# A third buffer for the diagonals of B, and a ring of five state units in a selective-scan kernel

### What does this kernel compute?

```python
# x: 16 sequences of 512 tokens x 256, float32
x = x + 0.5 * ffn(layernorm(x))      # int4-rounded 256x256 weight, bias, rank-16 addition
h = layernorm(x) * norm_w + norm_b
x_ssm, z = split(h @ Win)            # 512 channels each
u  = silu(causal_conv4(x_ssm) + conv_b)
dt = softplus(u @ dt_w + dt_b)
Bt, Ct = u @ Bp, u @ Cp              # 64 states each
def step(state, inp):                # over the 512 tokens
    state = state * exp(dt_t[:, :, None] * A) + (dt_t * x_t)[:, :, None] * B_t[:, None, :]
    y_t = einsum('bds,bs->bd', state, C_t)
x = x + ((y + u * D) * silu(z)) @ Wout
x = x + 0.5 * ffn(layernorm(x))
```

### What was edited?

Bd gets three buffers, and the request for the Bd of a pair goes out two pairs ahead, still once the pair before the current one has been forced; Cb stays double-buffered, requested one pair ahead as before. H has five units instead of six. The sums of a pair p, p+1 run in TensorE's steps p+2 and p+3 instead of p+3 and p+4. VectorE's multiplications by the gate stand three quarters of a unit earlier.

```diff
-DAR, HR = 2, 6
+DAR, HR = 2, 5
...
-    Bd, Cb = sb("Bd", [P, 2, 2, T]), sb("Cb", [P, 2, GS, T])
+    Bd, Cb = sb("Bd", [P, 3, 2, T]), sb("Cb", [P, 2, GS, T])
...
-            def load_block(b, seq, units):
-                blk = seq % NBLK
-                sp.wait_ge(forced, at(2 * units))
+            def load_b(blocks):
+                b, blk = blocks // (2 * NBLK), blocks % NBLK
+                sp.wait_ge(forced, at(2 * 2 * (blocks - 2)))
                 diag = dram["diag"][bass.ds(b % 2, 1), (2 * blk + 1) * EL:(2 * blk + 3) * EL].rearrange("o (i p f) -> p (o i) f", p=P, f=T)
-                sp.dma_start(Bd[:, seq % 2], diag).then_inc(d_in[seq % 2], 16)
-                sp.wait_ge(times_c, at(2 * units))
+                sp.dma_start(Bd[:, blocks % 3], diag).then_inc(d_in[blocks % 3], 16)
+            def load_c(blocks):
+                b, blk = blocks // (2 * NBLK), blocks % NBLK
+                sp.wait_ge(times_c, at(2 * 2 * (blocks - 1)))
...
-                    if scan and n % 2 == 0 and seq < 2 * NBLK - 1:
-                        load_block(b, seq + 1, GN * b + n)
+                    blocks = 2 * NBLK * b + seq
+                    if proj and n == GN - 4:
+                        sp.wait_ge(d_st, at(16 * 2 * NJ * (q + 1)))
+                    if proj and n == GN - 2:
+                        sp.wait_ge(c_st, at(16 * q + 16))
+                    if n % 2 == 0 and (scan if n < GN - 4 else proj):
+                        load_b(blocks + 2)
+                    if n % 2 == 0 and (scan if n < GN - 2 else proj):
+                        load_c(blocks + 1)
...
-                if close and n == 3 and i == 1:
+                if close and n == 2 and i == 2:
                     gate(c_, 2)
                     gate(c_, 3)
-                if scan and n == HALF + 3 and i == 1:
+                if scan and n == HALF + 2 and i == 2:
                     gate(b, 0)
                     gate(b, 1)
...
             def sum_states(b, n, late, scan, close):
-                p, j = (n - 4, 2 + late) if n % 2 == 0 else (n - 3, late)
+                p, j = (n - 2, late) if n % 2 == 0 else (n - 3, 2 + late)
```

More of the change, by code:

```diff
@@ L260, in layers @@
     z_in, du_in = [sem(f"z_in{i}") for i in range(2)], [sem(f"du_in{k}") for k in range(KI)]
-    d_in, c_in = [sem(f"d_in{i}") for i in range(2)], [sem(f"c_in{i}") for i in range(2)]
+    d_in, c_in = [sem(f"d_in{i}") for i in range(3)], [sem(f"c_in{i}") for i in range(2)]
     u_kept, d_blank, d_st, rs_one = sem("u_kept"), sem("d_blank"), sem("d_st"), sem("rs_one")
@@ L289, in _ @@
         def _(sp):
-            def load_block(b, seq, units):
-                blk = seq % NBLK
-                sp.wait_ge(forced, at(2 * units))
+            def load_b(blocks):
+                b, blk = blocks // (2 * NBLK), blocks % NBLK
+                sp.wait_ge(forced, at(2 * 2 * (blocks - 2)))
                 diag = dram["diag"][bass.ds(b % 2, 1), (2 * blk + 1) * EL:(2 * blk + 3) * EL].rearrange("o (i p f) -> p (o i) f", p=P, f=T)
-                sp.dma_start(Bd[:, seq % 2], diag).then_inc(d_in[seq % 2], 16)
-                sp.wait_ge(times_c, at(2 * units))
+                sp.dma_start(Bd[:, blocks % 3], diag).then_inc(d_in[blocks % 3], 16)
+            def load_c(blocks):
+                b, blk = blocks // (2 * NBLK), blocks % NBLK
+                sp.wait_ge(times_c, at(2 * 2 * (blocks - 1)))
                 rows = dram["c"][bass.ds(b, 1), GS * blk + 1:GS * (blk + 1) + 1, :].rearrange("o s t -> o (s t)")
-                sp.dma_start(Cb[:, seq % 2].rearrange("p s t -> p (s t)"), rows.to_broadcast([P, GS * T])).then_inc(c_in[seq % 2], 16)
+                sp.dma_start(Cb[:, blocks % 2].rearrange("p s t -> p (s t)"), rows.to_broadcast([P, GS * T])).then_inc(c_in[blocks % 2], 16)
             def load_z(b, k):
@@ L363, in step @@
                         load_du(q, when["load 0"].index(n))
[L364 to L367, removed]
             sp.wait_ge(zero, at(1))
@@ L712, in force @@
                 blk, k, u = n % HALF // 2, 2 * (n // HALF) + n % 2, GN * b + n
+                blocks = u // 2
                 if i == 0 and blk == 0:
@@ L715, in force @@
                 if i == 0 and n % 2 == 0:
-                    pe.wait_ge(d_in[blk % 2], at(16 * (b * NBLK + n // 4 + 1)))
+                    pe.wait_ge(d_in[blocks % 3], at(16 * (blocks // 3 + 1)))
                 pe.wait_ge(state_done, at(2 * u + i - 1))
@@ L724, in force @@
                             last = nc.tensor.matmul(out, UT[rows, k, j * P + h * HP:j * P + h * HP + HP],
-                                                    Bd[rows, blk % 2, i, j * P:(j + 1) * P].rearrange("p (t s) -> p t s", s=2),
+                                                    Bd[rows, blocks % 3, i, j * P:(j + 1) * P].rearrange("p (t s) -> p t s", s=2),
                                                     start=True, stop=True)
```

### Where does the old version spend its time?

How to read it: one execution, slowest core, us unless ns; L and a number is a source line. 1 busy time by engine, 2 the same in 40 slices (tenths; PEclk the granted TensorE clock), 3 DMA queues, 4 the chain that set the end, 5 groups by cost and what they waited for, 6 DMA issues and landing times.

```text
span 5415.9 us, 189369 instructions
## 1 busy us (share of the span) xinstructions
PE 4892.5 (90%) x85070; PEld 2799.0 (52%) x85070; DVE 4877.0 (90%) x4595; ACT 3903.5 (72%) x6659; POOL 5017.8 (93%) x2310
## 2 busy tenths in 40 slices
PE   4698999989999999999999999998999999999887
PEld 2354555555555555555555555555555555555554
DVE  1599999999999999999998999999999998999996
ACT  3777787777778777787777778677787777766564
POOL 0599999999999999999998999999999999999997
PEclk8899999999999999999999999999999999999999
DMA  5475565656556565665656656565565756556553
GB/s 170 145 178 188 172 190 186 176 192 173 188 181 182 191 175 197 174 187 190 176 190 167 194 181 179 193 178 189 179 184 183 179 192 174 187 180 173 194 184 118
DMA packets 578860, 976.04 MB, mean 180 GB/s; under 512 B 294881, under 2 KB 328450, under 8 KB 510466
## 3 DMA queue, kind: packets, MB, share of 16 engines
q1 hardware_dynamic: 313858, 961.82, 54.9%
q10 hardware_dynamic: 264192, 2.11, 3.0%
HBM read 875.74 MB, written 88.08 MB: 178 GB/s over the span
## 4 chain that ended last, share of the span: by engine, by line
PE 32%; POOL 32%; DVE 22%; issue 9%; DMA 3%; ACT 1%; SPq 0%; ACTq 0%; DVEq 0%; POOLq 0%
POOL H L661 29%; DVE H L603 19%; PE pUB L724 11%; PE Y L748 9%; PE pP L682 4%; PE pP L688 4%; DMA Bd<-scratch_diag 3%; PE pA L779 2%; DVE cv L554 2%; PE pA L773 2%; POOL duo L648 1%; POOL dto L642 1%; POOL lnv L637 1%; DVE X L558 0%; PE Y L737 0%
## 5 line engine op out<-in xcount | busy, mean ns | idle before, releaser
L661 POOL TENSOR_TENSOR H<-H,Cb 128x1024 f32<-128x1024 f32 x2048 | 4783.7, 2386 | 202.5 <-DVE H L603 198.4
L603 DVE TENSOR_TENSOR_SCAN H<-dA,pUB 128x512 f32<-128x512 f32 x4096 | 4634.1, 1199 | 344.6 <-PE pUB L724 329.1
L440 ACT ACTIVATE dA<-DT,w_negA 128x512 f32<-128x512 f32 x4096 | 2619.4, 710 | 1324.3 <-DVE H L603 1320.6
L724 PEld LDWEIGHTS pUB<-Bd,UT 64*64 64x64 f32 x65536 | 1868.6, 133 | 1884.3 <-DVE H L603 1051.3
L724 PE MATMUL pUB<-Bd,UT 64*64 64x128 f32 x65536 | 2234.2, 273 | 398.2 <-DVE H L603 312.1
L748 PE MATMUL Y<-H,w_ident 64*64 64x512 f32 x16384 | 2169.9, 598 | 5.9 <-POOL H L661 5.3
L748 PEld LDWEIGHTS Y<-H,w_ident 64*64 64x64 f32 x16384 | 516.4, 133 | 302.3 <-issue 245.6
L682 PE MATMUL pP<-hT,w_Win 128*128 128x512 f32 x512 | 263.9, 639 | 15.3 <-DVE cv L554 12.1
L688 PE MATMUL pP<-U,w_dt_w 128*128 128x512 f32 x512 | 260.2, 633 | 6.6 <-DVE absv L617 4.8
L440 ACT ACT_TABLE_LOAD x178 | 228.4, 1283 | 3.2
L554 DVE SCALAR_TENSOR_TENSOR cv<-pP,w_conv_w,cv 128x511 f32<-128x511 f32 (+2 forms) x192 | 139.2, 725 | 32.3 <-ACT cv L378 32.1
(11 more groups left out here) (80 smaller groups left out, 1701.0 us busy)
## 6 DMA issues: line engine op xcount, KB each, us to landing
Cb<-scratch_c SPq DMA_DIRECT2D x512, 1024.0 KB, 5.2
Bd<-scratch_diag SPq DMA_DIRECT2D x512, 512.0 KB, 6.0
scratch_diag<-H SPq DMA_DIRECT2D x16, 1024.0 KB, 16.9
scratch_z<-zo SPq DMA_DIRECT2D x64, 256.0 KB, 5.9
scratch_dt<-dto SPq DMA_DIRECT2D x64, 256.0 KB, 8.2
scratch_ut<-uto SPq DMA_DIRECT2D x64, 256.0 KB, 7.5
DT<-scratch_dt SPq DMA_DIRECT2D x64, 256.0 KB, 5.3
UT<-scratch_ut SPq DMA_DIRECT2D x64, 256.0 KB, 5.8
```

The source lines that it names most:

```text
L440: last = nc.scalar.activation(dA[:, n % DAR, j, :], DT[:, k, :], ACT.Exp, scale=c["negA"][:, k, GS * blk + j:GS * blk + j + 1])
L603: last = nc.vector.tensor_tensor_scan(H[:, u % HR, 2 * i + j, :], dA[:, n % DAR, 2 * i + j, :], pUB[:, i, :].rearrange("p (t s) -> p s t", ...
L661: nc.gpsimd.tensor_tensor(h[:, j:j + 2, :], h[:, j:j + 2, :], Cb[:, blk % 2, j:j + 2, :], ALU.mult).then_inc(times_c, 1)
L724: last = nc.tensor.matmul(out, UT[rows, k, j * P + h * HP:j * P + h * HP + HP], Bd[rows, blk % 2, i, j * P:(j + 1) * P].rearrange("p (t s) ...
```

### What were the times without the change?

| what | before |
|---|---|
| median of 3 runs | 5445.08 us (5436.83 to 5452.04) |
| profiled execution | 5417.77 us, span 5415.9 us, granted clock 0.988 |
| GpSimd busy | 5017.8 us (93%) |
| TensorE matmul busy | 4892.5 us (90%) |
| VectorE busy | 4877.0 us (90%) |
| ScalarE busy | 3903.5 us (72%) |
| one scan (VectorE), four in a unit | 1199 ns |
| one multiplication by C (GpSimd), two in a unit | 2386 ns |
| Bd, request to landing, median | 6.0 us (3.5 to 11.7) |
| Cb, request to landing, median | 5.2 us |

### Did it help?

Slower: a run takes 0.96% more time than it did.

The kernel with the change takes 5490.84 us (median of 4 runs, 5485.68 to 5516.81) against 5443.74 us before (4 runs): the ratio is 1.0096, with a 95% interval of 1.0075 to 1.0117, so it is slower by 47 us.

What follows compares the result with a forecast made beforehand. VectorE and GpSimd were taken to run at one pace, with GpSimd's lag capped tighter by the early sums; 16 sequences times 2.2 us more idling, +35 us, gave 5480 us, between 5375 and 5540 us.

Steps and rivals of the forecast that it cites:

- one limit on VectorE's lead: Late Bd requests behind GpSimd's lag hold VectorE at a lag of about 2.4 units; the third buffer removes this.
- 4.3 us less of lead: At the sums moved one unit forward, VectorE is held at about 1.5 units of lag, 4.3 us less.
- the prediction's sum: GpSimd enters VectorE's convolution units with 2 to 4 us less in hand and idles that much more: 16 times 2.2 us.
- the cost of one sequence: Extra GpSimd idling in the stretch of VectorE's convolutions: 2.2 us for each of 16 sequences, +35 us.
- one pace: Per unit, VectorE's four scans take 4.80 us and GpSimd's two multiplications 4.77 us, so only other work shifts the lag.
- the new limit's bite: At the early sums, 1.5 us was to spare before three more softplus groups of GpSimd's, 3.9 us each.
- the limit of about 1.5 units: A pair's early first sum needs GpSimd's half two units behind the following force, holding VectorE at about 1.5 units of lag.
- the limit that Bd sets: Bd requests stand behind Cb's, which await GpSimd; with a 6.0 us flight, VectorE is held at about 2.4 units of lag.
- strongest way to the other side: Bd waits are late transfers not caused by GpSimd's lag; half of 204 us comes off, 5345 us; chance of faster 0.29.

### Why was the prediction right, and where its size was off?

**The cause.** The change is slower because the sums stand one unit earlier, which lets VectorE lead GpSimd by less. TensorE issues a sum between two forces; if GpSimd has not yet multiplied the states to be summed, the next force waits, and VectorE's next scan with it. With the sums and their gates moved forward alone, the ring still six units and Bd still two buffers, the kernel took 5500.85 us, a ratio of 1.0100 to the kernel before, against 1.0096 for the whole change. Of the 64 units of a sequence, units 48 to 63 take 74.4 us instead of 72.4 us, and units 0 to 11 of the next sequence 68.1 us instead of 67.2 us (means of twelve sequences; unrounded 2.96 us together). Times 16 sequences that is 47 us, as much as the medians differ by (5490.84 less 5443.74 us). That it is so exactly this much is partly chance, as the two traces differ by another 1.5 us a sequence in units 28 to 47.

**The direction held, and most of the mechanism.** The prediction said that the third buffer removes one limit on VectorE's lead, that the earlier sums set a tighter one, and that GpSimd then enters the units with VectorE's convolutions (from unit 2 of the next sequence on) with less lag and idles more there. Each is in the traces. GpSimd's lag (the end of its work on a unit less the end of VectorE's, beyond one multiplication) falls from 7.0 to 4.4 us at unit 63, and its idle time in units 0 to 11 rises from 4.2 to 7.5 us. TensorE's waits for Bd are gone, while those for GpSimd ahead of the sums rise from 47 to 234 us (counted once where weight loads and matmuls wait at the same time). The prediction allowed 4.3 us less of lead; 2.6 us less were found at unit 63. More than 3.4 us could not be lost there: with the third buffer alone, where neither limit holds VectorE in these units, the lag is 7.8 us.

That less lag is itself what costs time in units 0 to 11, as the prediction's sum has it, did not come out. With the sums early in units 36 to 60 alone, GpSimd entered units 0 to 11 with 5.1 us of lag and idled there for 5.6 us, and they took 66.8 us, less than the 67.2 us before. With the first sum of a unit put behind the second force in units 48 to 63 of the changed kernel, the lag was 6.5 us, and units 0 to 11 took 71.3 us. Their 1.0 us more goes with the early sums, and their gates, that stand in these units.

**The term that was mis-sized is the cost of one sequence: 2.2 us, +35 us; measured were 47 us, 2.9 us a sequence.** The prediction chose it from 2 to 4 us without further working, and that it came within 12 us of the measured loss is partly luck, since two more of its steps missed. The first is that VectorE and GpSimd run at one pace, 4.80 and 4.77 us a unit, by the mean duration of one operation. Those durations overlap in the records. Without any wait 64 scans take 71.19 us, 1.11 us each, and 40 multiplications 93.05 us, 2.33 us each: 4.45 against 4.65 us a unit. So behind GpSimd's last softplus group (its work on dt for the next sequence, done by unit 48) VectorE gains 0.2 us a unit, and the lag grows there instead of standing still: with the third buffer alone from 4.8 us at unit 48 to 7.8 us at unit 63. The prediction put the new limit's bite into the softplus groups up to unit 48; it came behind them. Units 40 to 47 take 41.5 us in both kernels. The last group lifts the lag from 1.9 us at unit 47 to 4.6 us at unit 48, and from unit 51 on the sums hold it between 4.4 and 5.0 us. With the multiplication of 2.38 us that is 6.8 to 7.4 us: the limit of about 1.5 units, 7.2 us, that the prediction worked out was right. The Trainium skill, "Perfetto Trace Analysis", section "GPSIMD Engine Instruction", advises timing GpSimd by the spacing of the starts rather than by the reported duration. The trace agrees, with 2.33 us of spacing beside a reported 2.38 us, and shows the same for VectorE's scans, 1.11 beside 1.20 us.

**The second step that missed is the limit that Bd sets.** The prediction read the waits for Bd as GpSimd's lag in another form, which the chain of waits bears out (GpSimd, SyncE's queue, a transfer of 7.68 us, a force, a scan), but it gave the removal of that limit no gain. With the third buffer alone, and sums and ring as before, the kernel took 5426.65 us, a ratio of 0.9960 (0.9944 to 0.9976): 19 us faster, as VectorE ran units 48 to 63 in 71.1 us instead of 72.4 us and the lag rose to 7.8 us. The forecast's strongest way to the other side was that the waits for Bd are late transfers, half of whose 204 us comes off the time (5345 us). It is not what was found, and the 204 us are too many: they add the idle times of weight loads (139 us) and matmuls (65 us), which fall together; counted once TensorE waited 145 us. In the change even the 19 us are lost: with the early sums and two buffers TensorE waits 5 us for Bd in all, so the third buffer has next to nothing to remove.

**What was not the cause.** The ring of five costs nothing that can be seen: the early sums cost as much with six units, and in the trace after the change no scan waits for a sum to free a place of the ring. The gates' new place makes TensorE wait 44 us ahead of the skip product; with the gates one scan earlier that falls to 11 us, and the kernel still takes 5503.17 us, a ratio of 1.0099. And with the gates in their old place and the sums early in units 36 to 60 alone, units 48 to 59 took 55.6 us, as after the change, against 54.2 us before. What the gates' place costs elsewhere was not measured apart from the sums.

**What stays open.** Units 28 to 39 take between 63.1 us (before) and 67.6 us a sequence in the profiled executions; what makes them vary was not found, and they are why the two profiles differ by 68 us and not by 47 us. Part of the loss may lie there: in units 32 to 39 the five kernels with early sums in them (one from unit 36 on) took 44.0 to 46.5 us (44.1 after the change), the three others 41.9 to 43.4 us (41.9 before). After the change VectorE also waited there for ScalarE's decays, 1.3 us a sequence against 0.2 us before; but with the third buffer alone, which is faster, it was 1.1 us. With the sums early in units 8 to 28 alone the kernel lost 37 us, all of it outside the inner units; the cost of going back at unit 28 was not explained.

### What carries over to other kernels?

When two engines of nearly equal load have their extra work in different stretches, the lag between them is stored time, and each ring, request or in-order consumer that couples them caps it; the tightest cap counts, and it has to be let out in every unit between the stretch that fills the store and the one that spends it. Before a buffer is paid for with another one, ask what will stop the same engine next and how much sooner: here a third buffer alone gave 19 us, and the earlier sums that came with it took 55 us by themselves. Read the pace of an engine from a long run without gaps, not from the mean duration of one operation.

### What did the runs show of the hardware that was not expected?

Successive operations overlap in the records on both engines: 64 scans that are recorded with about 1.20 us each fill 71.19 us, and 40 multiplications recorded with about 2.38 us each fill 93.05 us. A difference of 4% in pace that the durations hide (4.80 and 4.77 us a unit against 4.45 and 4.65 us) decided here which engine leads: where nothing held VectorE, GpSimd's lag grew from 4.8 to 7.8 us in fifteen units.
